# Ten of the last MLP's fourteen narrow fp32 products as three fp32r products each, their operands split by three engines

### Which function is being tuned?

```python
def _binary_diff_weight(w, base):
    d = w - base
    coeff = jnp.mean(jnp.abs(d))
    return base + coeff * jnp.sign(d)
# x: (4, 256, 512); w1, w3: (1792, 512); w2: (512, 1792)
W1 = _binary_diff_weight(w1, mean_w1)
W2 = _binary_diff_weight(w2, mean_w2)
W3 = _binary_diff_weight(w3, mean_w3)
gate = jnp.einsum('bsh,ih->bsi', hidden_states, W1)
up = jnp.einsum('bsh,ih->bsi', hidden_states, W3)
h = jax.nn.silu(gate) * up
return jnp.einsum('bsi,hi->bsh', h, W2)
...
x = x + _layernorm(_L1_ffn_ref(_layernorm(x, axis=-1), L1_ffn_w1, L1_ffn_mean_w1, L1_ffn_w2, L1_ffn_mean_w2, L1_ffn_w3, L1_ffn_mean_w3), axis=-1)
```

### What was edited?

Blocks 0 to 3 (chunk narrow0) stay as they are. For blocks 4 to 13 the products are split: ScalarE makes the high parts of narrow1 to narrow3 once VectorE has made them whole, GpSimd makes the low part of narrow1 in four pieces, and VectorE the low parts of narrow2 and narrow3. The turned results of wide2 to wide6 are kept as a high part by ScalarE, and VectorE makes their low parts from PSUM (`wide_low`).

```diff
--- before.py
+++ after.py
@@ -1484,14 +1484,25 @@
     last = Places(nc, "last", shared_at, scratch_at)
     own_t = last("own_turned", [P, KM, P])
     gate_mid, wide_h = [last(f"gate{i}", [P, 256]) for i in range(2)], [last(f"wide{i}", [P, 256]) for i in range(2)]
-    wide_t = last("wide_turned", [P, F1, P])
+    wide_t, wide_th, wide_tl = last("wide_turned", [P, 4, P]), last("wide_turned_h", [P, F1 - 4, P], F32R), last("wide_turned_l", [P, F1 - 4, P], F32R)
     m_prod, m_gated, m_done, m_turned, m_kept, out_prod, out_done, narrow_used = (
         sem("wide_products"), sem("wide_gated"), sem("wide_done"), sem("wide_turned"), sem("wide_kept"),
         sem("out_products"), sem("out_stored"), sem("narrow_used"))
+    m_low, n_hi, n_lo_pool, n_lo = sem("wide_low"), sem("narrow_hi"), sem("narrow_lo_pool"), sem("narrow_lo")
     WIDE, NARROW = F1 // 2, (F1 + 3) // 4
     names_diff = [f"wide{j}" for j in range(WIDE)] + [f"narrow{j}" for j in range(NARROW)]
     used_at |= {f"wide{j}": (m_prod, j + 1) for j in range(WIDE)} | {f"narrow{j}": (narrow_used, j + 1) for j in range(NARROW)}
     M_BANKS, MT_BANKS, OUT_BANK = (1, 2), (3, 4), 5
+
+    def narrow_high(act, j):
+        act.wait_ge(w_whole, WIDE + j + 1)
+        dst = wh[j - 1][:, 0:chunks[index[f"narrow{j}"]][3]]
+        nc.scalar.activation(dst, raw_of(f"narrow{j}"), ACT.Copy).then_inc(n_hi, 1)
+
+    def narrow_low(eng, j, first, width, signal):
+        eng.wait_ge(n_hi, j)
+        part = slice(first, first + width)
+        eng.tensor_tensor(wl[j - 1][:, part], raw_of(f"narrow{j}")[:, part], f32(wh[j - 1][:, part]), ALU.subtract).then_inc(signal, 1)
 
     def whole(dve, name):
         i = index[name]
@@ -1523,6 +1534,7 @@
         def turn_wide(j):
             pe.wait_ge(m_done, j + 1)
             at_least(pe, m_kept, j - 1)
+            at_least(pe, m_low, j - 3)
             for c in range(2):
                 mm = nc.tensor.transpose(bank(MT_BANKS[j % 2])[:, c * P:(c + 1) * P], wide_h[j % 2][:, c * P:(c + 1) * P], ident)
             mm.then_inc(m_turned, 1)
@@ -1533,10 +1545,23 @@
                 turn_wide(j - 1)
         turn_wide(WIDE - 1)
         for f in range(F1):
-            if f % 4 == 0:
-                pe.wait_ge(w_whole, WIDE + f // 4 + 1)
-            pe.wait_ge(m_kept, f // 2 + 1)
-            mm = nc.tensor.matmul(bank(OUT_BANK), wide_t[:, f, :], raw_of(f"narrow{f // 4}")[:, (f % 4) * DM:(f % 4 + 1) * DM], start=f == 0, stop=f == F1 - 1)
+            part = slice((f % 4) * DM, (f % 4 + 1) * DM)
+            if f < 4:
+                if f == 0:
+                    pe.wait_ge(w_whole, WIDE + 1)
+                pe.wait_ge(m_kept, f // 2 + 1)
+                mm = nc.tensor.matmul(bank(OUT_BANK), wide_t[:, f, :], raw_of("narrow0")[:, part], start=f == 0, stop=False)
+            else:
+                j = f // 4
+                pe.wait_ge(n_hi, j)
+                if j == 1:
+                    pe.wait_ge(n_lo_pool, f - 3)
+                elif f % 4 == 0:
+                    pe.wait_ge(n_lo, j - 1)
+                if f % 2 == 0:
+                    pe.wait_ge(m_low, f // 2 - 1)
+                mm = split_product(bank(OUT_BANK), (wh[j - 1][:, part], wl[j - 1][:, part]), (wide_th[:, f - 4, :], wide_tl[:, f - 4, :]),
+                                   False, f == F1 - 1)
             if f == F1 - 1:
                 mm.then_inc(out_prod, 1)
             elif f % 4 == 3:
@@ -1552,11 +1577,20 @@
             nc.scalar.activation(gate_mid[j % 2][:, :], bank(M_BANKS[j % 2])[:, 0:256], ACT.Silu).then_inc(m_gated, 1)
             if j > 0:
                 keep_wide(act, j - 1)
+        narrow_high(act, 1)
         keep_wide(act, WIDE - 1)
+        for i in range(2, NARROW):
+            narrow_high(act, i)
 
     def keep_wide(act, j):
         act.wait_ge(m_turned, j + 1)
-        nc.scalar.activation(wide_t[:, 2 * j:2 * j + 2, :], bank(MT_BANKS[j % 2])[:, 0:256].rearrange("p (c q) -> p c q", q=P), ACT.Copy).then_inc(m_kept, 1)
+        dst = wide_t[:, 2 * j:2 * j + 2, :] if j < 2 else wide_th[:, 2 * j - 4:2 * j - 2, :]
+        nc.scalar.activation(dst, bank(MT_BANKS[j % 2])[:, 0:256].rearrange("p (c q) -> p c q", q=P), ACT.Copy).then_inc(m_kept, 1)
+
+    def wide_low(dve, j):
+        dve.wait_ge(m_kept, j + 1)
+        nc.vector.tensor_tensor(wide_tl[:, 2 * j - 4:2 * j - 2, :], bank(MT_BANKS[j % 2])[:, 0:256].rearrange("p (c q) -> p c q", q=P),
+                                f32(wide_th[:, 2 * j - 4:2 * j - 2, :]), ALU.subtract).then_inc(m_low, 1)
 
     AHEAD = GROUPS - COEFF_GROUP + 1
 
@@ -1577,8 +1611,13 @@
             dve.wait_ge(m_gated, j + 1)
             at_least(dve, m_turned, j - 1)
             nc.vector.tensor_tensor(wide_h[j % 2][:, :], bank(M_BANKS[j % 2])[:, 256:512], gate_mid[j % 2][:, :], ALU.mult).then_inc(m_done, 1)
+            if j > 2:
+                wide_low(dve, j - 1)
         for n in names[AHEAD + WIDE:]:
             whole(dve, n)
+        wide_low(dve, WIDE - 1)
+        narrow_low(nc.vector, 2, 0, CHUNK, n_lo)
+        narrow_low(nc.vector, 3, 0, CHUNK // 2, n_lo)
         dve.wait_ge(out_prod, 1)
         ln_moments_of(dve, Y_MLP1, bank(OUT_BANK))
         ln_normalise(dve, Y_MLP1, xn[:, 0, :], bank(OUT_BANK))
@@ -1712,6 +1751,8 @@
             att_pool(pool)
             ln_rstd_of(pool, Y_ATT)
             ln_rstd_of(pool, X_MLP1)
+            for i in range(4):
+                narrow_low(nc.gpsimd, 1, i * DM, DM, n_lo_pool)
             ln_rstd_of(pool, Y_MLP1)
 
         @block.vector
```

### What did one profiled run look like?

The page is one execution under the profiler, slowest core; times in us unless marked ns, Lnnn a source line. Parts: engine busy times, 40 slices in busy tenths (PEclk is TensorE's granted clock), DMA queues, the critical chain, the costliest instruction groups (busy, mean ns, idle before and its releaser), DMA issues.

```text
span 407.1 us, 6088 instructions; the slowest of 8 cores (396.8 to 407.1 us)
## 1 busy us (share of the span) xinstructions
PE 370.6 (91%) x2283; PEld 318.7 (78%) x2283; DVE 290.5 (71%) x365; ACT 254.8 (63%) x473; POOL 231.4 (57%) x161
## 2 busy tenths in 40 slices
PE   7989798888899999999799999899999979999992
PEld 6968698888898878998599888667777667788840
DVE  4654899999999778569776965647777633658732
ACT  3875779977678238578546698698988765201100
POOL 1497569999998315346525733279888978000000
PEclk9998989999999999999899999899999999999997
DMA  7970960300100554999991993958788853208400
GB/s 199 311 259 12 259 251 0 105 1 2 54 0 2 206 171 169 288 321 334 315 330 58 349 306 131 376 208 281 279 298 308 279 239 122 86 14 305 147 0 26
DMA packets 14845, 75.32 MB, mean 185 GB/s; under 512 B 1616, under 2 KB 2016, under 8 KB 9184
## 3 DMA queue, kind: packets, MB, share of 16 engines
q1 hardware_dynamic: 14672, 74.87, 54.8%
q10 hardware_dynamic: 144, 0.07, 0.1%
HBM read 74.65 MB, written 0.28 MB: 184 GB/s over the span
## 4 chain that ended last, share of the span: by engine, by line
PE 32%; POOL 18%; issue 17%; DVE 10%; ACT 10%; DMA 10%; SPq 1%; POOLq 0%; DVEq 0%; ACTq 0%
PE psum L348 7%; PE psum L350 7%; PE psum L349 7%; POOL ssm_scratch L674 6%; DMA beside_pair<-in_mlp_pair 5%; DMA keep_raw<-in_w_in 4%; POOL beside_pair L1141 4%; POOL keep_wl L268 3%; ACT keep_wh L258 3%; PE psum L1342 2%; PE psum L355 2%; PE psum L1334 2%; ACT work_probs L1419 2%; PE psum L1351 2%; PE psum L854 2%
## 5 line engine op out<-in xcount | busy, mean ns | idle before, releaser
L1141 POOL TENSOR_TENSOR beside_pair<-beside_pair 128x512 f32<-128x512 f32 x42 | 68.7, 1658 | 54.4 <-DMA beside_pair<-in_mlp_pair 53.0
L674 POOL TENSOR_TENSOR ssm_scratch<-ssm_scratch,ssm_cm 128x1024 f32<-128x1024 f32 x23 | 54.6, 2381 | 9.7 <-DVE ssm_scratch L794 9.7
L258 ACT ACTIVATE keep_wh<-keep_raw 128x2048 fp32r<-128x2048 f32 (+3 forms) x31 | 57.9, 1873 | 1.9 <-PE psum L350 1.5
L268 DVE TENSOR_TENSOR keep_wl<-keep_raw,keep_wh 128x2048 fp32r<-128x2048 f32 (+3 forms) x21 | 51.4, 2450 | 8.1 <-ACT keep_wh L258 8.1
L304 POOL TENSOR_TENSOR keep_ln_small<-keep_ln_small,keep_minus_half 128x1 f32<-128x1 f32 x13 | 7.6, 586 | 83.8 <-DVE keep_ln_small L300 83.8
L268 POOL TENSOR_TENSOR keep_wl<-keep_raw,keep_wh 128x512 fp32r<-128x512 f32 x32 | 48.3, 1541 | 10.1 <-ACT keep_wh L258 10.1
L348 PE MATMUL psum<-keep_xh,keep_wh 128*128 128x256 f32 x168 | 49.4, 294 | 1.0 <-DVE keep_xl L331 0.7
L350 PE MATMUL psum<-keep_xh,keep_wl 128*128 128x256 f32 x168 | 48.1, 286 | 0.0
L349 PE MATMUL psum<-keep_xl,keep_wh 128*128 128x256 f32 x168 | 47.9, 285 | 0.0
L854 PE MATMUL psum<-keep_const,ssm_scratch 128*128 128x128 f32 x272 | 36.5, 274 | 6.0 <-POOL ssm_scratch L674 5.7
L348 PE MATMUL psum<-over_split_diag_h,over_normed_u_turned_h 128*128 128x256 f32 x112 | 35.5, 317 | 3.2 <-DVE over_normed_u_turned_l L812 2.4
(11 more groups left out here) (207 smaller groups left out, 969.8 us busy)
## 6 DMA issues: line engine op xcount, KB each, us to landing
beside_pair<-in_mlp_pair SPq DMA_DIRECT2D x21, 1024.0 KB, 7.5
keep_raw<-in_mlp_pair SPq DMA_DIRECT2D x10, 1024.0 KB, 5.1
keep_raw<-in_w_q SPq DMA_DIRECT2D x8, 1024.0 KB, 9.7
keep_raw<-in_w_o SPq DMA_DIRECT2D x8, 1024.0 KB, 9.6
keep_raw<-in_w_gu SPq DMA_DIRECT2D x5, 1024.0 KB, 8.1
keep_raw<-in_w_kv SPq DMA_DIRECT2D x5, 1024.0 KB, 9.5
keep_raw<-in_w_in SPq DMA_DIRECT2D x3, 1024.0 KB, 14.4
keep_raw<-in_w_out SPq DMA_DIRECT2D x2, 1024.0 KB, 16.1
```

What stands on the lines that cost most here:

```text
L258: nc.scalar.activation(hi_of(name), raw_of(name), ACT.Copy).then_inc(w_hi, 1)
L268: ins = eng.tensor_tensor(lo_of(name)[:, part], raw_of(name)[:, part], f32(hi_of(name)[:, part]), ALU.subtract)
L674: nc.gpsimd.tensor_tensor(slot[h][s % 2], slot[h][s % 2], weights(4 * h, 4), ALU.mult).then_inc(weighted_pool, 1)
L1141: ins = nc.gpsimd.tensor_tensor(dw[i % 2][:, part], dw[i % 2][:, part], dm[i % 2][:, part], ALU.subtract)
```

### How fast was the old version?

| what | value |
|---|---|
| time, median of 3 runs | 404.36 us (403.94 to 406.08) |
| the profiled execution's own time | 409.18 us |
| its span, slowest core | 407.1 us |
| PE busy | 370.6 us (91%) |
| DVE busy | 290.5 us (71%) |
| ACT busy | 254.8 us (63%) |
| POOL busy | 231.4 us (57%) |
| high part of a chunk, ACT, L258 | 31 times, mean 1873 ns |
| low part of a 128x2048 chunk, DVE, L268 | 21 times, median 2292 ns |
| low part of a 128x512 piece, POOL, L268 | 32 times, median 1286 ns |

### What happened to the run time?

The kernel now needs 1.4% more time.

The changed kernel took 410.57 us (median of 6 runs, 409.57 to 412.14), the kernel before 405.44 us in the same comparison: a ratio of 1.0138, 95% interval 1.0111 to 1.0165. The change makes the kernel 1.4% slower, about 5.6 us. The medians here are over all runs and the ratios over undisturbed ones.

A forecast was written before the change was run, and what follows sets the result against it. TensorE bounds the last stage, but waits for GpSimd's fourth piece near 399.2; seven products of 0.68 us then end at 404.0 against 399.8 before, 4.2 us more: 408.6 us, range 403.8 to 412.5.

The forecast's parts named there:

- The bound: Last stage: TensorE's 14 narrow products take 12.18 us; ten split ones cost 6.8 us in place of 8.7, saving at most 1.9.
- The late operands: Narrow1: ScalarE's high part runs 387.14 to 389.05; four products run to 391.1, then four each wait for a GpSimd piece.
- Taking turns: GpSimd's four low pieces and VectorE's work mostly alternate; pieces end near 392.4, 396 and, for the fourth, 399.2.
- a share of some 70% for VectorE: In narrow1 to narrow3's preparation, VectorE was assumed to get some 70% of each overlap with GpSimd.
- the prediction's own 5.7 us of VectorE's work and 5.0 of GpSimd's: From 389.05: VectorE's rest of two wholes and two low parts, 5.7 us, beside GpSimd's four pieces, 5.0 us alone.
- The clock, which was mis-sized: TensorE's pauses in the last stage may drop its clock to 0.50; given little weight, only widening the range upward.
- The reason given: Little was put on a fallen TensorE clock because the last products wait for GpSimd first.
- the 4.8 us for the last seven products: Block 7 and the six behind it, after GpSimd's fourth piece, take 7 x 0.68 = 4.8 us, to 404.0.
- the sum of 4.2 us: End of the narrow products: 404.0 where before they ended at 399.8, so 4.2 us more.
- VectorE's wide low parts: Wide chunks: low parts of 0.4 us each fit into VectorE's idle 0.9 us of each step and cost nothing.
- The way to the other side: GpSimd keeps 1.25 us a piece beside VectorE; products end at 398.9, time 403.5 us; no separate chance given.

### Why the kernel became slower, and where the prediction held

The prediction was 408.6 us with a range of 403.8 to 412.5, and slower by over 0.5% was given a chance of 0.70. The changed kernel took 410.57 us, 1.4% above the kernel before.

The main cause: GpSimd makes the low part of one weight chunk while VectorE works on others, and the two engines take turns by whole instructions. GpSimd's four pieces took 9.71 us, where four alone took 5.00 in the kernel before, and TensorE's products wait for each of them. With VectorE's later low parts left out, the third piece took 1.28 us in place of 3.31, so the pieces are not slow by themselves. With the pieces left out, the stretch from the first narrow product to the layer norm fell from 17.75 to 11.03 us, below the 12.22 of the kernel before, and the time from 410.6 to 403.8 us. With the same four pieces made by VectorE they took 2.49 us, the stretch 14.46 us on the slowest core (12.9 us on six of the eight), and the kernel 406.9 us.

The second cause is TensorE's clock: in the pauses that these waits make it falls from 2.4 to 1.2 GHz, which costs 1.3 to 2.4 us of the stretch, as far as the run with filler products for TensorE in the pauses shows.

The Trainium skill, "SBUF — State Buffer", section "Who interferes with whom", says that a VectorE instruction with two SBUF inputs contends with a GpSimd instruction that reads SBUF, and that the one that comes second waits until the first has finished. The trace agrees: a piece of 1.28 us with VectorE out of the way took 3.31 us behind a VectorE subtraction of 2.29 us, and the VectorE instruction that makes the last chunk whole, 1.2 us alone, took 2.29 us behind a piece. The same section has VectorE instructions with at most one SBUF input, outside its 2-port performance modes, not contending with GpSimd. The trace agrees in the one place that shows it: VectorE's low part of the last wide chunk, with one input in PSUM, took 0.41 us within a GpSimd piece, as much as with GpSimd idle.

Step by step:

- **The bound.** TensorE's 14 narrow products were said to set the end at 12.18 us, and each split product to cost 0.68 us in place of 0.87. Both held: at full clock, split products behind one another start 0.68 us apart after the change too. What the split alone is worth was put at 1.9 us at most. With GpSimd's part left out the stretch was 1.2 us shorter than before, and not 1.9: 0.3 us of the difference is a pause in which TensorE waited for VectorE, the rest is open.
- **The late operands.** ScalarE's high part was to begin 0.5 us ahead of the first narrow product and end 1.4 us behind it. It began 0.6 us ahead and ended 1.3 us behind it. Blocks 4 to 7 were to wait for GpSimd piece by piece. Blocks 5, 6 and 7 did (1.3, 2.3 and 0.6 us); block 4 hardly waited, as the first piece was done when the products ahead of it ended.
- **Taking turns.** GpSimd's fourth piece was put at 11.6 us behind the first narrow product, from a share of some 70% for VectorE. It came at 11.1 us. That the two engines take turns was right, the picture of a share was not: the pieces took 2.0, 2.2, 3.3 and 2.2 us, each its own 1.25 and the rest of a VectorE instruction. The first two were put at 4.8 and 8.4 us behind the first narrow product and came at 3.4 and 5.6 us. There is luck in the fourth: the prediction's own 5.7 us of VectorE's work and 5.0 of GpSimd's add up to 10.7 us, which would put it at 12.1 us and the forecast at 409.1 us. The kernel before already showed the rule: four pieces beside one low part of VectorE took 7.06 us, which is 5.00 and that instruction's 2.29 less 0.23, and VectorE's own 2.73 us were 0.44 more, the rest of a piece.
- **The clock, which was mis-sized.** The prediction put little on TensorE's pauses and kept them for the upper end of the range. In the pause of 2.3 us the granted clock fell from 1.00 to 0.50, on every core, and the seven products behind the last piece took 6.5 us in place of 4.8. With filler products in the pauses the clock stayed at 1.00, the stretch was 16.3 us on every core where it had been 17.6 to 18.7 us, and the median time went from 410.7 to 408.7 us. The reason given, that the last products wait for GpSimd first, is the step that failed: the clock stayed low for 3 us beyond the last wait. The term of the sum that was mis-sized is thus the 4.8 us for the last seven products: it was 6.5 us. Less the 0.5 us by which GpSimd was done earlier than forecast, this is why the sum of 4.2 us came out low against 5.5 us in the traces and 5.6 us in the times. The time lay inside the range.
- **VectorE's wide low parts.** They were said to fit into its idle time and cost nothing. Each took 0.41 us, the idle time before VectorE's product went from 0.86 or 0.99 to 0.53 or 0.66 us, and the products of one wide chunk still start 3.68 us apart.
- **The way to the other side**, GpSimd at its lone pace beside VectorE's work on int8 signs, did not come. In the first two pieces GpSimd had only that work beside it and they took 4.2 us in place of 2.5; they took as long with VectorE's later low parts left out.

The terms add up. The four pieces end 11.1 us behind the first narrow product; seven products at full clock add 4.8, and the hand-overs from GpSimd to TensorE and from TensorE to the norm 0.35, which is 16.25 us. The stretch with filler products was 16.3. Against 12.2 us before, that is 4.1 us by the turns of the two engines, less what the split gives back. The low clock adds the other 1.5 us on this core; the other cores lost up to 0.7 us more by it.

The Trainium skill, "TensorE: Matmul & The Clock Gate", section "What's actually happening", has just two levels of this clock, full and half. The traces agree: the single matmuls behind the pause start 0.43 us apart, those at full clock 0.23.

### What carries over to other kernels?

Before giving GpSimd a job that feeds the critical path, add up what VectorE does in that time with both inputs in SBUF: here the two sums stood one behind the other, and the order is by whole instructions, so the durations of VectorE's instructions say how long a short GpSimd piece may wait. Date each operand against the moment at which its product could start, and price a pause of TensorE in two ways, with and without half-speed products behind it. Here a pause of 2.3 us behind one of 1.3 was followed by them on every core, a single one of 2.15 us on two cores of eight; since the slowest core sets the time, two were enough. A cheaper product is worth only what the slowest of its operands lets through: here 1.2 us, seen only with GpSimd's part left out, against a loss of 5.5 us with it.

### What did the runs show that I had not expected?

- The alternation is exact enough to work out ends from it: with each instruction waiting for the whole of the other engine's, each end comes out within 0.2 us from the end before it.
- The cost of the fallen clock differs from core to core in one execution, 17.59 to 18.73 us for the same work with the same GpSimd time of 9.71 to 9.73 us. With the clock held up, the eight cores agree within 0.05 us.
- The same pause does not drop the clock on every core. With all low parts on VectorE, TensorE paused 2.15 us on all eight cores; the granted clock fell to 0.50 on two, with a stretch of 14.5 us, and stayed at 1.00 to the end of the stretch on six, with 12.9 us. Why the cores differ is not shown.
- After a pause TensorE did not come back to full clock with the first products. In the changed kernel the clock was still at 0.50 nearly 5 us behind the end of the pause of 2.3 us, and with all low parts on VectorE, on the slowest core, three split products, 3.7 us, passed before the starts of single matmuls were 0.23 us apart again.
